# Another order of the steps inside each attention block of the first layer, and expert steps laid among them by weight

## What was changed

A fixed list `ROUND` gives the order within a round, and `weighted` in place of `merged` lays the expert steps by weights (`SHARE`) rather than evenly by the count of steps. No step is added or taken out: 311 steps before and after. `ACT1` takes `exp` three places later, not two.

```diff
-'ACT1': {'exp': 2},
+'ACT1': {'exp': 3},
+ROUND = ([('lmm', 0, 0), ('bucket', 1), ('exp', 0, 0), ('sc', 1, 0), ('turn', 1), ('lmm', 0, 1), ('kv', 0), ('q', 0, 0), ('sc', 1, 1), ('exp', 0, 1),
+        ('q', 0, 1), ('mt', 1), ('fin', 0, 0), ('pair', 1, 0), ('proj', -1), ('fin', 0, 1), ('pair', 1, 1), ('av', 1, 0), ('av', 1, 1), ('half', 1,
+        0), ('half', 1, 1), ('norm', 1)])
+SHARE = {'lmm': 1, 'proj': 4, 'turn': 0.6, 'av': 0.3, 'kv': 4, 'fin': 1.5, 'exp': 1.5, 'sc': 1.5}
...
-    return attn[:lo] + merged([attn[lo:hi], ffn]) + [("diag",)] + last
+    return attn[:lo] + weighted(attn[lo:hi], lambda s: SHARE.get(s[0], 1), ffn) + [("diag",)] + last
```

More of the change, by code:

```diff
@@ L122 @@
  'ACT2': {'l2': 3, 'fl': 4, 'fs': 1, 'pj': 1, 'bi': 1}}
-LAST = ([("back0", n) for n in range(8)]
[3 rows of a table removed]
+ROUND = ([('lmm', 0, 0), ('bucket', 1), ('exp', 0, 0), ('sc', 1, 0), ('turn', 1), ('lmm', 0, 1), ('kv', 0), ('q', 0, 0), ('sc', 1, 1), ('exp', 0, 1),
+        ('q', 0, 1), ('mt', 1), ('fin', 0, 0), ('pair', 1, 0), ('proj', -1), ('fin', 0, 1), ('pair', 1, 1), ('av', 1, 0), ('av', 1, 1), ('half', 1,
+        0), ('half', 1, 1), ('norm', 1)])
+SHARE = {'lmm': 1, 'proj': 4, 'turn': 0.6, 'av': 0.3, 'kv': 4, 'fin': 1.5, 'exp': 1.5, 'sc': 1.5}
+LAST = ([('back0', n) for n in range(0, 6)] + [('back0', 7), ('back0', 6), ('bucket',), ('turn',), ('mom', 0), ('sc', 0), ('sc', 1), ('wc', 0)] +
+        [('back0', n) for n in range(8, 12)] + [('mt',), ('mom', 1), ('ln1', 0), ('pair', 0), ('wc', 1)] + [('back0', n) for n in range(12, 16)] +
+        [('rt', 1, 0), ('ln1', 1), ('mom', 2), ('wc', 2), ('rt', 1, 1), ('pair', 1), ('av', 0), ('ln1', 2), ('av', 1), ('rt', 1, 2), ('half', 0),
+        ('half', 1), ('norm',), ('mom', 3), ('ln1', 3), ('rt', 1, 3)])
 HEAD = ([("pj", 1, 0), ("ds", 1)] + [("scatter1", n) for n in range(2 * NT)]
@@ L149, in order_one @@
     for a in range(NB + 1):
[L150 to L186, removed]
+        for name, back, *rest in ROUND:
+            b = a - back
+            if 0 <= b < NB and (name != "q" or b % 2 == 0):
+                attn.append((name, b // 2 if name == "q" else b, *rest))
+            if a == 0 and name == "kv":
+                attn += [("experts", 0)] + [("scatter", n) for n in range(12)]
+            elif a == 0 and (name, *rest) == ("q", 1):
+                attn += [("bias",)]
+            elif a == 0 and (name, *rest) == ("fin", 0):
+                attn += [("scatter", n) for n in range(12, NT)]
     ffn = pipelined(tuple(zip(("y0", "g0", "h0"), PLAN["lags0"])) + (("x0", 0),), NTL[0])
```

## The computation

```python
# first layer, attention, for each block of 256 tokens and each of 16 heads of 8 features
Q, K, V = heads(Wq), heads(Wk), heads(Wv)
logitsK = einsum('bhtlk,kr->bhtlr', tanh(K @ planes) / scale, protos_T)   # 8 tables x 16 buckets
probsK  = softmax(logitsK)                       # over the 16 buckets of a table
bucket_K, bucket_V = probsK^T @ K, probsK^T @ V  # 128 buckets x 8
attn = softmax(Q @ bucket_K^T / sqrt(8))
out  = (attn @ bucket_V) @ Wo.T + bo
# first layer, experts: each token to its top expert i
y = (a * sigmoid(g)) @ w2[i] + b2[i],  where (a, g) = split(x @ w1[i] + b1[i])
# x = x + attention + experts; the second layer (delta rule attention, top-2 experts) follows
```

## Where the time went without the edit

| | us |
|---|---|
| median of 3 runs | 745.07 |
| lowest and highest | 743.72, 748.51 |
| the profiled execution, its own time | 745.96 |
| its span, first to last instruction | 744.2 |
| TensorE busy | 559.8 (75%) |
| VectorE busy | 440.5 (59%) |
| ScalarE busy | 207.2 (28%) |
| GpSimd busy | 187.1 (25%) |
| mean granted TensorE clock | 0.843 |

### Profiler output for the unedited kernel

The page is one execution under the profiler, slowest core; times in us unless marked ns, Lnnn a source line. Parts: engine busy times, 40 slices in busy tenths (PEclk is TensorE's granted clock), DMA queues, the critical chain, the costliest instruction groups (busy, mean ns, idle before and its releaser), DMA issues.

```text
span 744.2 us, 17825 instructions
## 1 busy us (share of the span) xinstructions
PE 559.8 (75%) x7491; PEld 383.2 (51%) x7491; DVE 440.5 (59%) x925; ACT 207.2 (28%) x370; POOL 187.1 (25%) x141
## 2 busy tenths in 40 slices
PE   4844786859886777868677998887778789898472
PEld 3523564646565555656344445433377676774331
DVE  5693668475845757476443696736714342748835
ACT  2322332334242332433031153111111112333221
POOL 1263110302111120302870487200000000006532
PEclk9877799998989998989565998989858989899575
DMA  7545012311331131320220015455413555421112
GB/s 225 132 120 156 1 56 94 100 50 54 97 100 50 51 100 51 100 64 11 33 29 0 30 46 143 115 150 131 120 33 93 162 155 140 120 67 42 40 30 60
DMA packets 80976, 62.27 MB, mean 84 GB/s; under 512 B 10080, under 2 KB 74368, under 8 KB 80896
## 3 DMA queue, kind: packets, MB, share of 16 engines
q1 hardware_dynamic: 74448, 53.62, 24.9%
q0 software_dynamic: 4864, 6.30, 3.6%
q10 hardware_dynamic: 1584, 1.21, 0.5%
HBM read 44.10 MB, written 12.32 MB: 76 GB/s over the span
## 4 chain that ended last, share of the span: by engine, by line
PE 45%; DVE 17%; issue 8%; SPq 7%; ACT 6%; POOL 4%; DMA 2%; DVEq 0%; ACTq 0%; POOLq 0%
SPq L643 5%; PE ps L844 5%; PE ps L887 5%; PE ps L1001 4%; DVE small L1188 3%; POOL X L1779 3%; PE ps L975 3%; PE ps L903 3%; PE ps L874 2%; PE ps L852 2%; DVE small L1158 2%; DVE BIG L1163 2%; PE ps L795 2%; PE ps L773 2%; PE ps L1009 2%
## 5 line engine op out<-in xcount | busy, mean ns | idle before, releaser
L1762 POOL TENSOR_TENSOR BIG<-BIG,small 128x2048 f32<-128x2048 f32 x16 | 58.9, 3684 | 245.0 <-DVE small L1171 245.0
L1745 POOL DMA_INDIRECT xs<-BIG,small x48 | 52.5, 1094 | 34.8 <-DVE small L1086 21.0
L844 PEld LDWEIGHTS ps<-BIG 128*128 128x128 f32 x368 | 48.8, 206 | 4.4 <-issue 1.4
L1803 POOL TENSOR_TENSOR BIG<-BIG 128x512 f32<-128x512 f32 x4 | 4.4, 1094 | 184.7 <-DVE BIG L1474 184.7
L1001 PE MATMUL ps<-BIG 128*128 128x128 f32 x312 | 49.7, 309 | 1.4 <-ACT BIG L1572 1.1
L844 PE MATMUL ps<-BIG 128*128 128x128 f32 x368 | 48.2, 288 | 0.0
L874 PE MATMUL ps<-KV,BIG 32*32 32x32 f32 x2368 | 34.7, 204 | 16.1 <-DVE KV L1432 8.6
L1001 PEld LDWEIGHTS ps<-BIG 128*128 128x128 f32 x312 | 43.5, 216 | 5.6 <-issue 2.5
L1132 DVE TENSOR_SCALAR BIG<-ps 128x128 f32<-128x128 f32 x62 | 17.6, 284 | 47.9 <-PE ps L1010 37.0
L1188 DVE TENSOR_REDUCE small<-ps 128x8 f32<-128x1024 f32 x32 | 37.7, 1218 | 12.6 <-PE ps L773 12.6
L887 PE MATMUL ps<-XT,BIG 128*128 128x512 f32 x96 | 44.6, 624 | 0.0
(11 more groups left out here) (248 smaller groups left out, 1129.5 us busy)
## 6 DMA issues: line engine op xcount, KB each, us to landing
BIG<-in_w SPq DMA_DIRECT2D x23, 512.0 KB, 3.7
BIG<-in_w SPq DMA_DIRECT2D x23, 256.0 KB, 3.8
BIG<-in_wg SPq DMA_DIRECT2D x39, 128.0 KB, 2.1
BIG<-in_wu SPq DMA_DIRECT2D x39, 128.0 KB, 2.2
BIG<-in_wd SPq DMA_DIRECT2D x39, 128.0 KB, 2.3
BIG<-BIG SPq DMA_DIRECT2D x64, 71.4 KB
BIG<-xs SPq DMA_DIRECT2D x62, 64.0 KB, 3.1
ys<-BIG SPq DMA_DIRECT2D x62, 64.0 KB, 1.9
```

Of the source, the lines that this page charges most:

```text
L844: t = e.matmul(bank(step)[:, i:i + 128], WT[j % NWT][:, o + i:o + i + 128], XsT[j % 2], start=False, stop=(i == 384))
L1745: e.indirect_dma_start(XSd[L], bass.IndirectOffsetOnAxis(ap=posi[:, 16 * k + n:16 * k + n + 1], axis=0), xn[:, n, :], None).then_inc(d_sca ...
L1762: e.tensor_tensor(v, v, bc_last(zz[i], 16), ALU.mult).then_inc(p_ready, 1)
```

## A guess before measuring

No engine fills a round; its chain of hand-overs between in-order engines bounds it. Head and rounds put the first gather at 307.3, plus 16.8 for clock 324.1, against 355.75: 31.65 us saved, 745.07 to 713.4, range 701 to 734.

## Measured

Run time went down by 5.2%.

The changed kernel takes 708.16 us (median of 4 runs, 704.71 to 711.86), the kernel before 746.15 beside it (743.72 to 748.51). The ratio is 0.9475, with a 95% interval of 0.9433 to 0.9516. The forecast was 713.4, in a range of 701 to 734. The profiled execution took 709.09, with a span of 707.3 and a mean granted clock of 0.882 (before 745.96, 744.2 and 0.843).

What follows compares the result with a forecast made beforehand.

Steps and rivals of the forecast that it cites:

- The walk: Rounds 1 to 7 stepped through four in-order engines at full-clock durations; first gather at 307.3 us before the clock term.
- The mechanism: In each round, reordered steps lie beside VectorE's passes and shorten hand-overs; `sc` 0 no longer stands behind `turn`.
- The lower clock: TensorE matmuls slowed after idle time in the loop: 2.4 us for each of seven rounds, 16.8 in all.
- the lower clock goes as well: Rival for the loop's rounds: denser rounds keep 2.4 GHz, kernel at 701 us; chance 0.15.
- The head: Before the first `bucket`: `fin` ahead of the bias splitting brings `bucket` 0 to 58.95 from 63.60, 4.65 us earlier.
- Tail and second layer: Behind the first gather: no change, 0 us each; tail stays at 48 to 49 us, second layer at 340.
- the signs named for "right": Expected trace marks, among them rounds 2 to 7 at 36.5 to 40 us, first gather near 324, tail 48 to 49.
- stall in each round: Rival for the loop: the step-through misses a stall, 3.4 us in six rounds, kernel at 734 us; chance 0.15.
- the expert steps only change places: Rival for the loop: rounds stay at 40 to 43 us, kernel at 741 us; chance 0.06.
- GpSimd's multiply did not become the bound: Rival for the loop: GpSimd's multiply, with 3.4 us slack, comes late and holds up `bucket`; 755 us, chance 0.04.

Runs made afterwards that it cites:

- (1): Changed kernel's order of a block, with the expert steps laid in evenly by count as before instead of by weight; 714.56 us, ratio 0.9551.
- (4): Changed kernel with `half` 0 put back between `av` 0 and `av` 1, the second `fin` left early; 718.18 us, ratio 0.9614.

## Looking back

### Why the prediction was right

**The walk** was right. The seven rounds by the walk are 34.65, 35.7, 36.2, 35.9, 34.6, 36.8 and 34.5 us; the trace has 37.87, 35.55, 38.44, 36.59, 36.66, 37.49 and 35.02. In the four whose granted clock is 1.00 (2, 4, 6 and 7) the walk misses by -0.15, 0.7, 0.7 and 0.5. In round 3 the waits before `sc` 1 and `mt` were put at 0.9 and 2.1 and are 0.96 and 2.26; in round 5 the wait before `sc` 1 was put at 3.2 and is 3.3. GpSimd's second multiply of round 3 ends at 171.90 with the next `bucket` at 175.21: 3.3 us of slack, forecast 3.4.

**The mechanism** was right, and the runs show which parts of it carry the gain. Undone one at a time, `kv` beside VectorE's second passes is worth 21.7 us of the loop, the `half` behind both `av` 12.8, the earlier second `fin` 4.0 with it, `sc` 0 ahead of `turn` 3.8, and the weights 4.4. The first two are clear of the 4 us or so by which a loop differs from one execution to the next, the other three are not. These don't add up to the 34.5 that the loop gained: each piece that is undone also shifts the expert steps behind it and the stretches at the lower clock.

**The lower clock** was mis-sized. The term was 2.4 us for each of seven rounds, 16.8; the loop exceeds the walk by 9.3, which is 1.3 a round, with 7.5 of it in the three rounds below 1.00 (1, 3 and 5). So half of the rival "the lower clock goes as well" came true. The argument against it, that the clock of a round doesn't follow its busy time, was no argument: in the changed kernel the clock falls behind a wait, and the four rounds without a wait of 2 us or more keep it, the busier and the less busy ones alike. Nor did the waits "of 2.6 us and more" stand ahead of each slow stretch of before, as the prediction has it: the wait before `mt` in round 3 was 2.25, and the one ahead of the stretch of round 4 was 1.75, before a `y`. What makes one wait cost the clock and another not stays open. The Trainium skill (TensorE: Matmul & The Clock Gate, What's actually happening) has activity as what releases the throttle. The four rounds at 1.00 agree in so far as no round before was above 0.96; but round 3 was busier (32.55 us of 38.44) than round 4 (29.66 of 36.59), and had 0.91 where that had 1.00.

**The head** was mis-sized the other way. The splitting beside the multiply was taken at 0, with a bound of 1.3 us at `bucket`; `bucket` 0 came 3.04 late, and 2.21 of that are GpSimd's wait for the second `fin`, since one instruction of the splitting stands still for the whole multiply. The bound was drawn from a growth by half, for which no row spoke. It was too small for an instruction of VectorE that can be held up for as long as GpSimd's runs.

**Tail and second layer** were taken at 0 each, and are -3.6 and +2.9 us. The first is the granted clock behind the last gather, as above. The second lies in untouched code. Neither is clear of what the same code behind the gathers does from one execution to another (352.6 to 361.8 us from the last gather on), and the spans of the changed kernel's four runs alone go from 702.9 to 710.1.

In sum: the first gather was forecast at 324.1 and came at 319.61 (+3.0 by the head, -7.5 by the loop), with -3.6 by the tail and +2.9 by the second layer: 709.1 for 714.3. Errors of both signs partly cancel here, so that the total came this close is in part luck; the rounds at full clock are where the walk itself is borne out. Two of the signs named for "right" came out otherwise: rounds 2 to 7 took 35.0 to 38.4 us and not 36.5 to 40, and the tail 45.0 and not 48 to 49.

**The other rivals.** No stall in each round was missed, as the four rounds at full clock show. That the expert steps only change places fell with the rounds of 35 to 38 us. GpSimd's multiply did not become the bound: no wait of `bucket` behind the first shows it, not even with the second `fin` put back. The 755 us of that rival do not fit its own terms: with 3.4 us of slack in each of seven rounds they go with a multiply that is 9.3 us late, not 10.3.

### What to carry to other kernels

Where no engine fills a round, walk the round over all in-order engines with durations of the trace, and look for the longest read-out on one engine that has nothing of the other engine's work beside it: here `kv`, with the expert steps that its weight draws along, moved behind the second `lmm`, was worth more than any other piece. Put each short transpose that waits for a copy behind one more product, so that the copy is hidden (clear of the spread for `half`, not for `turn`). Price a wait of TensorE of about 2 us or more twice, since the matmuls behind it may run at the lower clock (in the changed kernel they did behind each of 2.25 us and more and behind none of up to 1.84; before, a wait of 1.75 had them, and in another kernel one of 2.36 had none). Expect a change of weights for one wait to open others. And before a piece of a few us is called a gain, look at how far two executions of one order differ: here by 4.3 us of loop.

### What the runs showed of the hardware

An instruction of VectorE that reads and writes SBUF can stand still until GpSimd's multiply of two SBUF inputs is over. A TENSOR_SCALAR of 96x128 with one input took 3.81 us for 0.46 (0.22 elsewhere), the same work with two inputs 3.87, and a TENSOR_TENSOR 1.18 for 0.22, each until the multiply's end. In (1), in (4) and with `turn` first, the same TENSOR_SCALAR took 3.81 to 3.83. GpSimd's own time stayed at 3.67 to 3.70, and VectorE's reduction of 128x2048 beside it at 2.23. So the hold-up does not grow with the VectorE instruction but with what is left of GpSimd's. The Trainium skill (GPSIMD Engine Reference, Key points) names contention of GpSimd with VectorE instructions that have two SBUF inputs, and with those in a 2-port perf mode. The rows of two inputs agree; whether the TENSOR_SCALAR with its one input ran in such a mode, no trace here shows.
